# The last three pieces of a two-layer graph kernel, multiplied for one half of the nodes and then the other

**Profile.** The page is one execution under the profiler, slowest core; times in us unless marked ns, Lnnn a source line. Parts: engine busy times, 40 slices in busy tenths (PEclk is TensorE's granted clock), DMA queues, the critical chain, the costliest instruction groups (busy, mean ns, idle before and its releaser), DMA issues.

```text
span 998.4 us, 12355 instructions
## 1 busy us (share of the span) xinstructions
PE 975.5 (98%) x4112; PEld 745.5 (75%) x4112; DVE 672.3 (67%) x828; ACT 415.5 (42%) x482; POOL 16.7 (2%) x15
## 2 busy tenths in 40 slices
PE   7999999999998999999999999999999999999997
PEld 3455667777786778888878888887788888877785
DVE  5998888899895655555466555454755555478985
ACT  1132232242353444444344444343444444457874
POOL 0000000000000000000000000000000000000000
PEclk9999999999999999999999999999999999999999
DMA  8976766655574566665666665665656665669992
GB/s 342 384 260 221 254 220 242 214 218 201 199 263 160 171 210 209 205 198 189 211 206 202 222 201 183 213 205 190 229 194 210 207 199 197 203 209 314 410 384 92
DMA packets 67069, 225.68 MB, mean 226 GB/s; under 512 B 7232, under 2 KB 11584, under 8 KB 67008
## 3 DMA queue, kind: packets, MB, share of 16 engines
q1 hardware_dynamic: 62784, 222.79, 65.5%
q10 hardware_dynamic: 4224, 2.10, 0.7%
HBM read 222.76 MB, written 2.10 MB: 225 GB/s over the span
## 4 chain that ended last, share of the span: by engine, by line
PE 92%; DVE 4%; DMA 2%; issue 1%; ACT 1%; SPq 0%; DVEq 0%; ACTq 0%
PE p_cur L589 16%; PE p_cur L591 15%; PE p_cur L590 15%; PE p_next L589 10%; PE p_next L591 10%; PE p_next L590 10%; PE p_cur L574 9%; PE p_cur L601 3%; DMA raw<-a_pieces 2%; DVE col_sum L394 2%; PE p_turn L645 2%; PE p_first L656 1%; PE p_deg L622 1%; PE p_rows L611 1%; DVE a_lo L400 0%
## 5 line engine op out<-in xcount | busy, mean ns | idle before, releaser
L400 DVE TENSOR_TENSOR a_lo<-raw,a_hi 128x1024 fp32r<-128x1024 f32 x344 | 414.7, 1225 | 233.7 <-ACT a_hi L307 227.9
L307 ACT ACTIVATE a_hi<-raw 128x1024 fp32r<-128x1024 f32 x344 | 353.7, 1055 | 332.7 <-PE p_next L591 301.5
L589 PE MATMUL p_cur<-a_hi,v_hi 128*128 128x512 f32 x688 | 284.6, 414 | 0.0
L591 PE MATMUL p_cur<-a_hi,v_lo 128*128 128x512 f32 x688 | 268.4, 390 | 0.0
L590 PE MATMUL p_cur<-a_lo,v_hi 128*128 128x512 f32 x688 | 268.1, 390 | 0.0
L589 PE MATMUL p_next<-a_hi,v_hi 128*128 128x512 f32 x448 | 186.8, 417 | 2.3 <-DVE v_lo L496 2.3
L591 PE MATMUL p_next<-a_hi,v_lo 128*128 128x512 f32 x448 | 175.1, 391 | 0.0
L590 PE MATMUL p_next<-a_lo,v_hi 128*128 128x512 f32 x448 | 174.4, 389 | 0.0
L589 PEld LDWEIGHTS p_cur<-a_hi,v_hi 128*128 128x128 f32 x688 | 129.3, 188 | 35.7 <-issue 10.6
L590 PEld LDWEIGHTS p_cur<-a_lo,v_hi 128*128 128x128 f32 x688 | 129.4, 188 | 33.9 <-issue 8.6
L591 PEld LDWEIGHTS p_cur<-a_hi,v_lo 128*128 128x128 f32 x688 | 129.1, 188 | 27.7
(11 more groups left out here) (60 smaller groups left out, 281.3 us busy)
## 6 DMA issues: line engine op xcount, KB each, us to landing
raw<-a_pieces SPq DMA_DIRECT2D x416, 512.0 KB, 4.3
yt<-x_nat SPq DMA_DIRECT2D x8, 256.0 KB, 10.7
vt<-x_t SPq DMA_DIRECT2D x8, 256.0 KB, 4.8
out<-nat ACTq DMA_DIRECT2D x8, 256.0 KB, 7.5
th<-theta SPq DMA_DIRECT2D x1, 320.0 KB, 11.5
wt<-w_t SPq DMA_DIRECT2D x1, 64.0 KB, 11.4
bb<-b SPq DMA_DIRECT2D x1, 64.0 KB, 11.3
al<-alpha SPq DMA_DIRECT2D x1, 0.5 KB, 9.5
```

Of the source, the lines that this page charges most:

```text
L307: nc.scalar.activation(a_hi[:, slot(i), :], raw[:, i % RAW_SLOTS, :], ACT.Copy).then_inc(hi_ready, 1)
L400: nc.vector.tensor_tensor(a_lo[:, slot(i), :], raw[:, i % RAW_SLOTS, :], a_hi[:, slot(i), :].bitcast(F32), ALU.subtract).then_inc(lo_ready, 1)
L589: nc.tensor.matmul(bank[:], vh, hi, start=starts and t == 0, stop=False)
L591: ins = nc.tensor.matmul(bank[:], vl, hi, start=False, stop=ends and t == PT - 1)
```

**Old kernel.**

| | before |
|---|---|
| median of three runs | 1000.23 us |
| profiled execution, own time | 1000.18 us |
| its span | 998.4 us |
| mean granted TensorE clock | 0.993 |
| PE / DVE / ACT busy | 975.5 / 672.3 / 415.5 us |
| share of PE in the chain that ended last | 92% |

**Reference program.**

```python
# layer 0
A = a * adj + (1 - a) * I
x = layernorm(x + relu((A @ x / A.sum(1)[:, None]) @ W.T + b))
# layer 1, Chebyshev terms, K = 5
t = [x, adj @ x]
for _ in range(2, K):
    t.append(2 * (adj @ t[-1]) - t[-2])
out = layernorm(x + sum(coeff[k] * (t[k] @ theta[k]) for k in range(K)))
```

**Patch.** The closing of the last row becomes a stage of its own, `tail`. The products of its last three pieces are issued first for the 256 nodes of the first half, into `p_cur`, then for the second half, into `p_next[0]`. The first join covers all 512 nodes, the second adds `p_next[0]` to the second half. Transposes, statistics, root and normalisation go by halves of two tiles, each transposed tile in a PSUM bank of its own; of each half one tile is normalised on ScalarE and stored from its queue, the other on VectorE and stored from SyncE's queue. Of the bookkeeping, the dispatch lines and the semaphores are left out below.

```diff
+TAIL = 3
+HALF = BLK // 2
+TPH = MT // 2
...
+        p_tile = [p_turn, p_first, p_rows, p_next[1]]
...
@@ sync, after the loop over pieces
+            for q in range(2):
+                t = TPH * q + 1
+                sp.wait_ge(tile_dve, q + 1)
+                sp.dma_start(out[steps[LAST]["n"], :, t, :], nat[:, ln_index(LAST) % 2, t4(t)]).then_inc(tile_stored, 16)
@@ scalar
+            def finish(g):
+                slot_of = ln_index(g) % 2
+                for q in range(2):
+                    act.wait_ge(half_var, q + 1)
+                    act.wait_ge(rstd_ready, ln_index(g))
+                    nc.scalar.activation(std[:, q * TPH:(q + 1) * TPH], mv[:, q * TPH:(q + 1) * TPH, 1], ACT.Sqrt,
+                                         bias=eps[:]).then_inc(half_std, 1)
+                    t = TPH * q
...
+                    act.wait_ge(half_rstd, q + 1)
+                    nc.scalar.activation(nat[:, slot_of, t4(t)], p_tile[t][:, :P], ACT.Identity,
+                                         bias=shift[:, t:t + 1], scale=rstd[:, t:t + 1]).then_inc(tile_act, 1)
+                    act.wait_ge(tile_act, q + 1)
+                    act.dma_start(out[steps[g]["n"], :, t, :], nat[:, slot_of, t4(t)]).then_inc(tile_stored, 16)
@@ vector
+            def finish(g):
+                s, n, slot_of = steps[g]["s"], steps[g]["n"], ln_index(g) % 2
+                dst = vt[:, s % 2, col(n)]
+                def join_first():
+                    dve.wait_ge(half_done, 1)
+                    nc.vector.scalar_tensor_tensor(out=dst, in0=p_cur[g % 2][:], scalar=TWICE[s], in1=dst,
+                                                   op0=ALU.mult, op1=ALU.subtract).then_inc(half_joined, 1)
+                def join_second():
+                    dve.wait_ge(half_done, 2)
+                    dve.wait_ge(half_joined, 1)
+                    nc.vector.scalar_tensor_tensor(out=dst[:, HALF:], in0=p_next[0][:, :HALF], scalar=TWICE[s],
+                                                   in1=dst[:, HALF:], op0=ALU.mult, op1=ALU.add).then_inc(half_joined, 1)
+                def variance_half(q):
+                    dve.wait_ge(half_turned, q + 1)
+                    for t in range(q * TPH, (q + 1) * TPH):
+                        ins = nc.vector.bn_stats(stats[:, t, :], p_tile[t][:, :P])
+                    link(ins)
+                    for t in range(q * TPH, (q + 1) * TPH):
+                        ins = nc.vector.bn_aggr(mv[:, t, :], stats[:, t, :])
+                    ins.then_inc(half_var, 1)
+                def normalise_half(q):
+                    two = slice(q * TPH, (q + 1) * TPH)
+                    dve.wait_ge(half_std, q + 1)
...
+                    link(nc.vector.reciprocal(rstd[:, two], std[:, two]))
+                    nc.vector.scalar_tensor_tensor(out=shift[:, two], in0=mv[:, two, 0], scalar=-1.0, in1=rstd[:, two],
+                                                   op0=ALU.mult, op1=ALU.mult).then_inc(half_rstd, 1)
...
+                    t = q * TPH + 1
+                    nc.vector.tensor_scalar(nat[:, slot_of, t4(t)], p_tile[t][:, :P], mv[:, t, 0:1],
+                                            rstd[:, t:t + 1], ALU.subtract, ALU.mult).then_inc(tile_dve, 1)
...
+                join_first()
+                variance_half(0)
+                join_second()
+                normalise_half(0)
+                variance_half(1)
+                normalise_half(1)
@@ tensor
+            def finish(g):
+                s, n, j = steps[g]["s"], steps[g]["n"], steps[g]["s"]
+                def product(h, q):
+                    pc = pieces[h]
...
+                    dst = p_next[0][:, :HALF] if q else p_cur[g % 2][:, :HALF]
...
+                    for t in range(PT):
+                        cols = slice(t * BLK + q * HALF, t * BLK + (q + 1) * HALF)
+                        hi, lo = a_hi[:, slot(h), cols], a_lo[:, slot(h), cols]
...
+                        nc.tensor.matmul(dst, vh, hi, start=q == 1 and h == tail[0] and t == 0, stop=False)
+                        nc.tensor.matmul(dst, vh, lo, start=False, stop=False)
+                        ins = nc.tensor.matmul(dst, vl, hi, start=False, stop=h == tail[-1] and t == PT - 1)
...
+                def turn_half(q):
+                    pe.wait_ge(half_joined, q + 1)
...
+                    for t in range(q * TPH, (q + 1) * TPH):
+                        ins = nc.tensor.transpose(p_tile[t][:, :P], vt[:, s % 2, tile(n, t)], ident[:])
+                    ins.then_inc(half_turned, 1)
+                for h in tail:
+                    product(h, 0)
+                for h in tail[:-1]:
+                    product(h, 1)
+                turn_half(0)
+                product(tail[-1], 1)
+                turn_half(1)
```

More of the change, by code:

```diff
@@ L115, in emit @@
             stages = CLOSING[0 if pc["s"] == 0 else 2 if pc["s"] == SWEEPS - 1 else 1]
+            if g == len(steps) - 1:
+                stages = [(0, "tail")]
             closing.extend((pos + d, (stage, g)) for d, stage in stages)
@@ L155, in graph_layers @@
     FINAL = (SWEEPS - 1) * NB
+    LAST = len(steps) - 1
+    tail = range(len(pieces) - TAIL, len(pieces))
     with ExitStack() as ctx:
@@ L220, in graph_layers @@
         stored = [sem(f"stored{q}") for q in range(2)]
+        half_done, half_joined, half_turned = sem("half_done"), sem("half_joined"), sem("half_turned")
+        half_var, half_std, half_rstd = sem("half_var"), sem("half_std"), sem("half_rstd")
+        tile_act, tile_dve, tile_stored = sem("tile_act"), sem("tile_dve"), sem("tile_stored")
         def col(n):
@@ L321, in normalise @@
                                          scale=rstd[:, t:t + 1]).then_inc(nat_ready, 1)
+            def finish(g):
[6 more added lines that the diff above has]
+                    t = TPH * q
+                    if q == 0:
+                        act.wait_ge(stored[slot_of], 16 * ((g - FINAL) // 2))
+                    act.wait_ge(half_rstd, q + 1)
[3 more added lines that the diff above has]
+                    act.dma_start(out[steps[g]["n"], :, t, :], nat[:, slot_of, t4(t)]).then_inc(tile_stored, 16)
             for h in range(AHEAD):
@@ L342, in _ @@
                 q = ln_index(g)
-                if kind == "dev":
+                if kind == "tail":
+                    finish(g)
+                elif kind == "dev":
                     deviation(q)
@@ L361, in _ @@
                     nc.scalar.activation(v_hi[:, (s + 1) % 2, col(n)], p_turn[:], ACT.Copy).then_inc(v_hi_ready, 1)
-            for done in stored:
-                act.wait_ge(done, 16 * NB // 2)
+            act.wait_ge(tile_stored, 16 * MT)
+            act.wait_ge(stored[0], 16 * NB // 2)
+            act.wait_ge(stored[1], 16 * (NB // 2 - 1))
         @block.vector
@@ L497, in split_v_lo @@
                                         v_hi[:, (s + 1) % 2, col(n)].bitcast(F32), ALU.subtract).then_inc(v_lo_ready, 1)
+            def finish(g):
[21 more added lines that the diff above has]
+                    dve.wait_ge(half_std, q + 1)
+                    if q == 0:
+                        dve.wait_ge(nat_ready, MT * ln_index(g))
+                    link(nc.vector.reciprocal(rstd[:, two], std[:, two]))
+                    nc.vector.scalar_tensor_tensor(out=shift[:, two], in0=mv[:, two, 0], scalar=-1.0, in1=rstd[:, two],
+                                                   op0=ALU.mult, op1=ALU.mult).then_inc(half_rstd, 1)
+                    if q == 0:
+                        dve.wait_ge(stored[slot_of], 16 * ((g - FINAL) // 2))
+                    t = q * TPH + 1
+                    nc.vector.tensor_scalar(nat[:, slot_of, t4(t)], p_tile[t][:, :P], mv[:, t, 0:1],
+                                            rstd[:, t:t + 1], ALU.subtract, ALU.mult).then_inc(tile_dve, 1)
+                kept = made_by[s, n]
+                if kept in part:
+                    dve.wait_ge(part_kept, part[kept] + 1)
+                dve.wait_ge(rstd_ready, ln_index(g))
+                join_first()
[4 more added lines that the diff above has]
+                normalise_half(1)
@@ L521, in _ @@
                     g = pieces[i]["g"]
-                    if i == steps[g]["last"]:
+                    if g != LAST and i == steps[g]["last"]:
                         join(g)
@@ L530, in _ @@
                 g = i
-                if kind == "deg":
+                if kind == "tail":
+                    finish(g)
+                elif kind == "deg":
                     inverse_degrees(g)
@@ L657, in first @@
                 ins.then_inc(first_done, 1)
-            for kind, i in order:
-                if kind == "cur":
+            def finish(g):
+                s, n, j = steps[g]["s"], steps[g]["n"], steps[g]["s"]
+                def product(h, q):
+                    pc = pieces[h]
+                    if q == 0:
+                        pe.wait_ge(hi_ready, pc["at"] + 1)
+                        pe.wait_ge(lo_ready, pc["at"] + 1)
```

(27 more changed lines are left out.)

**After the run.** About level: a run takes 0.31% less time than it did.

| | before | after |
|---|---|---|
| median (7 runs each) | 1000.20 us | 997.18 us |
| lowest to highest | 998.73 to 1001.84 us | 996.16 to 997.64 us |
| ratio, 95% interval | | 0.9969 [0.9958, 0.9981] |
| profiled execution, own time | 1000.18 us | 996.16 us |
| its span | 998.4 us | 994.4 us |

The change made the kernel faster by 0.31%, 1.9 to 4.2 us by the interval. Busy times tell nothing here: PE is busy as long as before. Only the end of the timeline shows the gain. The mean granted clock differs by 0.002, and most of that is the ending itself: from the first product of the last three pieces to the end it was 0.85 over 12.05 us before and 0.99 over 9.67 us after, a loss of 1.8 us against 0.1 us. While those products ran it was 1.00 in both profiles, the 2.4 GHz level.

What follows compares the result with a forecast made beforehand. TensorE sets the end, then a serial ending; half-width products were taken as load-bound. Last issue 1.1 us later, less some 0.4 us from stores, net about 0.6 us later: 1000.8 us, range 998.8 to 1003.2 us.

Steps and rivals of the forecast that it cites:

- Its last step: End of the kernel: last issue 1.1 us later, less some 0.4 us from the stores, taken as net about 0.6 us later.
- a half-width product bound by its weight load, at 0.195 us: Last three pieces on TensorE: 36 half-width products take 7.0 us where 18 take 4.0 us, ending products 3.0 us later.
- the prediction's sum: From 986.4 us through products, second join at 994.2 us and VectorE until 995.6 us to the last issue at about 996.7 us.
- a pace of 0.15 us: Half-width products if loads hide: last issue near 994.9 us, time about 999.2 us; no chance of its own given.
- The case of 0.3 us: Half-width products at about 0.3 us each: 36 need 10.8 us, time about 1005 us; slower by over 0.3% got 0.11.
- The chain behind the products: After the last products at 993.8 us: second join 994.2, VectorE until 995.6, last issue at about 996.7 us.
- stores of a quarter of the size on two queues: Final stores after the last issue: smaller size and two queues may give back some 0.4 us.

**Why the prediction was wrong.**

It forecast no measurable change, 1000.8 us with a range of 998.8 to 1003.2 us. The median is 997.18 us, below the range and 0.31% faster than before. (Its last step is off by a little: 1.1 us later less 0.4 us for the stores is 0.7 us, not 0.6 us.)

- **Main cause of the outcome.** The closing of the last row's first half (join, transposes, statistics) runs behind the second half's products, and this costs TensorE almost nothing. From the first product of the last three pieces to the end of the profiled span, here called the stretch, the kernel took 12.05 us before and 9.67 us after. With the products alone put back to full width it took 11.21 us, so the split is worth 1.54 us of the 2.38 us. With one large store alone put back it took 10.37 us: the small stores are worth 0.70 us. From the issue of the last store to the end it took 2.72 to 2.82 us in the three profiles with one store of 256 KB, and 1.99 to 2.07 us in the three with stores of 64 KB. With the norm of all four tiles put back on ScalarE as well it took 10.61 us: the second engine is worth 0.24 us once the products are split. Undoing the split costs 1.54 us and undoing norm and store 0.94 us, 2.48 us in sum, so together they account for the stretch. The means of the whole times agree: the kernel with whole products is 1.56 us slower than the change, the one with norm and store put back 0.95 us.
- **The step that failed: a half-width product bound by its weight load, at 0.195 us.** The change makes 36 products of 256 columns out of 18 of 512, each with its own weight load. The prediction priced them at the mean duration of a weight load, 188 to 191 ns. But durations of successive loads overlap, and the pace is the distance between starts: 36 half-width products ran at 0.12 us, 4.3 us in all, where the prediction had 7.0 us. This alone put the end 2.7 us too late: with 0.12 us in the prediction's sum and its other terms kept, the last store would be issued at 994.0 us instead of 996.7 us, and the measured place is 993.95 us (7.60 us into the stretch, which starts at 986.35 us in the profile before). That it fits so closely is luck in part: the last product came 0.2 us sooner than this sum has it, and the chain behind it was 0.2 us longer. The trace of before already showed the pace. The 64 loads for one-column products, whose mean duration is 191 ns, have 8.2 us of busy time together, 0.13 us each, so they overlap. The timeline of PEld (the weight loads) shows eight of them in a row:

```profile
36.74 0.97 PEld L622 LDWEIGHTS p_deg<-ones,half_sum 128*128 128x128 f32 x8 [0.74 <-issue]
```

  Eight loads of 0.19 us fill 0.97 us, so they start (0.97 - 0.19) / 7 = 0.11 us apart. With the first half's products cut to 128 columns the same floor appeared: 0.11 us a product. By its columns a product of 256 takes about as long (an estimate: half of the 0.227 us of 512 columns is 0.113 us), so its load costs almost nothing beside it. The Trainium skill, "TensorE: Matmul & The Clock Gate", section "LDWEIGHTS (loading the stationary operand)", gives a load as its columns divided by 1.2 in nanoseconds; an estimate by it is 107 ns for 128 columns. The 0.11 us of these traces agrees with that in size, and the durations of 188 to 191 ns do not. Whether the floor is the load's own or another cost of each product stays open.
- **The other cases it named.** Closest was a pace of 0.15 us, with the last store issued near 994.9 us (its own terms give 995.1 us) and 999.2 us in all; the measured pace of 0.12 us is faster still. The case of 0.3 us took half of the 0.6 us of a full-precision product of 512 columns. That is again a duration: in the profile before, twelve such products take 5.15 us in the chain, 0.43 us each.
- **The chain behind the products was right in its length.** The prediction put the first half's reciprocal, shift and tile on VectorE ahead of the second half's statistics, and 2.9 us from the last product to the issue of the last store. The trace shows that order, with the second statistics at 990.32 us behind the tile at 989.99 us. From the end of the last product in the chain (988.32 us plus two transposes and six products, 989.27 us) to that issue at 992.33 us it is 3.06 us. It had this chain start at the second join. In the trace the first half's root ends as late (989.69 against 989.71 us), so by these rows faster last products alone would have gained next to nothing; no run tried it.
- **The stores were undersized.** Some 0.4 us was allowed for stores of a quarter of the size on two queues; from the last issue to the end it was 0.75 us less. 256 KB landed after 2.3 us, 64 KB after 1.6 to 1.7 us. The Trainium skill, "DMA: Bandwidth & Descriptors", section "Anatomy of one DMA — SWDGE (gpsimd) path", fits 2.0 us plus bytes at 436 GB/s for DMAs issued from GpSimd; an estimate from it is 0.45 us between the two sizes. These stores were issued from ScalarE's and SyncE's queues, and their measured 0.6 to 0.7 us decides.
- **Where the rest lies.** The medians of the first seven runs of each differ by 3.0 us and the stretch by 2.38 us. Against 29 later runs of the kernel before (median 999.62 us, mean 999.29 us) the change is 2.44 us faster by the median and 2.26 us by the mean. So the ending accounts for the gain within the scatter of the runs, and nothing measurable is left for the work ahead of it. That the first seven runs of before came out slower is scatter as far as is known. The start of the stretch varies too, from 984.73 to 987.19 us over six profiles of kernels that do the same work up to there; what makes it vary is not shown.

**What to carry to other kernels.**

Price a pipelined instruction by the distance between its starts in a stream that is bound by it, not by its mean duration; cutting a product in two costs almost nothing as long as each part's columns still take as long as the floor of one product. Here that was so: 0.12 us at 256 columns against a floor of 0.11 us, 4.3 us in all instead of 4.1 us. At the end of a kernel, where nothing is left to overlap, work the last products by parts so that one part's closing runs behind the next part's products; it takes enough products between the two to cover the join, here twelve at 0.12 us over a join of 0.7 us. The last store counts from its issue to the end, so let its last portion be small: here 2.1 us with 64 KB instead of 2.8 us with 256 KB.

**What the runs showed of the hardware.**

Products of the rounded operands started 0.227 us apart at 512 columns, 0.12 us at 256 and 0.11 us at 128, each with its own weight load whose recorded duration stayed at about 0.19 us. A mean duration of an overlapping instruction is not the time that it adds to a stream. Closing the last row by halves on two engines, without splitting the products, moved the issue of the last store by only 0.06 us, since root, reciprocal and shift then stand twice in the chain. Normalising all four tiles on ScalarE instead of two, with the products split, moved it by 0.29 us: ScalarE took 0.35 us longer, and VectorE, freed of its tile, started the second half's aggregation only 0.06 us sooner, since it then waited for the transposes.
